# Two transformer blocks: three banks for scores, and projections and turned maxima in the rings of scores and maxima

### What is the reference?

```python
def attn(x):                                  # first block
    q, k, v = heads(x @ Wq.T + bq), heads(x @ Wk.T + bk), heads(x @ Wv.T + bv)
    w = softmax(einsum('bshd,bzhd->bhsz', q, k) / sqrt(8))
    return einsum('bhsz,bzhd->bshd', w, v).reshape(b, s, 128) @ Wo.T + bo

def ffn(x):                                   # second block
    q, k, v = heads(Wq, bq), heads(Wk, bk), heads(Wv, bv)
    q = (q / norm(q) + query_embedding) * softplus(temperature)
    h = softmax(q @ k.T / sqrt(8)) @ v        # by head
    gates = softmax(h @ Wr.T + br); sw = softmax(h @ Ws.T + bs)
    gate = 2 * sw[0] * (sw[0] + sw[1]) + 2 * sw[1] * 3 * sum(top3(gates))
    return (h * gate) @ Wp.T + bp

x = x + attn(layernorm(x))
x = x + ffn(layernorm(x))
```

### What was edited?

XB is gone and its bank is the third bank of ST. Every use of ST (scores and the extras t, q, n, k, read by ScalarE) and of MX (maxima, the turned maxima and the extras v, y, r, z, read by VectorE) is numbered in order, and one semaphore for each ring, `st_taken` and `mx_taken`, says how many have been read. An extra is read in the step in which it is made, behind that step's exponentials or maxima; before, ScalarE read it in the next step, behind the second exponential. For the second block's K, ScalarE now writes a float32 copy KT from the bank and from that the first bf16 part, and GpSimd subtracts the two; before, ScalarE wrote the bf16 part from the bank and VectorE subtracted from the bank. The second bf16 part of K is made 12 steps behind the projection (before: 2). The last eleven steps use the three banks of ST for scores.

```diff
+ACT_KINDS, DVE_KINDS = ("t", "q", "n", "k"), ("v", "y", "r", "z")
+SCORE_BANKS = 3
+ST_USE, MX_USE = {}, {}
+
+
+def _number_banks():
+
+    def rows_of(pm, qt):
+        for hh in range(2):
+            MX_USE["row", pm, qt, hh] = len(MX_USE)
+
+    for qt in range(TILES):
+        rows_of(0, qt)
+    MX_USE["turn", 0] = len(MX_USE)
+    for qt in range(FIRST_AHEAD):
+        rows_of(1, qt)
+    for p in range(ALL_PAIRS):
+        for s in range(TILES):
+            if s == TURN_STEP and p + 1 < ALL_PAIRS:
+                MX_USE["turn", p + 1] = len(MX_USE)
+            for ahead, qt in due(p, s):
+                if p + ahead < ALL_PAIRS:
+                    rows_of(p + ahead, qt)
+            for j in range(4):
+                ST_USE["score", p, s, j] = len(ST_USE)
+            for extra in extra_at(p, s):
+                use = ST_USE if extra[0] in ACT_KINDS else MX_USE
+                use[extra] = len(use)
+
...
-        ST = ctx.enter_context(nc.psum_tensor("ST", [128, 2, HALF], F32))
+        ST = ctx.enter_context(nc.psum_tensor("ST", [128, SCORE_BANKS, HALF], F32))
         MX = ctx.enter_context(nc.psum_tensor("MX", [128, 2, 2 * HALF], F32))
         PV = ctx.enter_context(nc.psum_tensor("PV", [128, HALF], F32))
-        XB = ctx.enter_context(nc.psum_tensor("XB", [128, HALF], F32))
...
-        wide_bank = [ST[:, 0, :], ST[:, 1, :], MX[:, 0, 0:HALF], MX[:, 0, HALF:]]
+
...
-        def wide(p, s):
-
-            return (p, s) >= (ALL_PAIRS - 2, TURN_STEP)
-
-        def score_bank(p, s, j):
-            return wide_bank[j] if wide(p, s) else ST[:, j % 2, :]
+        def st_bank(use):
+            return ST[:, use % SCORE_BANKS, :]
+
+        def mx_bank(use):
+            return MX[:, use % 2, 0:HALF]
...
+                use = MX_USE["row", pm, qt, hh]
                 if kh == 0:
-                    wait(pe, mx_taken, 2 * TILES * pm + 2 * qt + hh - 1)
+                    wait(pe, mx_taken, use - 1)
...
-                done = nc.tensor.matmul(MX[:, hh, here], STQ[rows, pm % BUFS, qt * 128:(qt + 1) * 128],
+                done = nc.tensor.matmul(MX[:, use % 2, here], STQ[rows, pm % BUFS, qt * 128:(qt + 1) * 128],
...
             def turn_maxima(pm):
 
-                pe.wait_ge(mx_taken, 2 * TILES * pm + 2 * TILES)
-                wait_read(last_tile(pm - 1, TURN_STEP, turning=True), pm)
-                nc.tensor.transpose(XB[0:2 * TILES, 0:128], NM[:, pm % 2, :], w["ident"]).then_inc(xb_full, 1)
+                use = MX_USE["turn", pm]
+                pe.wait_ge(mx_taken, max(use - 1, MX_USE["row", pm, TILES - 1, 1] + 1))
+                nc.tensor.transpose(mx_bank(use)[0:2 * TILES, 0:128], NM[:, pm % 2, :], w["ident"]).then_inc(mx_ready, 1)
+
+            def extra(kind, g, n):
+
+                if kind in ACT_KINDS:
+                    use = ST_USE[kind, g, n]
+                    pe.wait_ge(st_taken, use - SCORE_BANKS + 1)
+                    tile(kind, g, n, st_bank(use)).then_inc(st_ready, 1)
+                else:
+                    use = MX_USE[kind, g, n]
+                    pe.wait_ge(mx_taken, use - 1)
+                    tile(kind, g, n, mx_bank(use)).then_inc(mx_ready, 1)
 
             def scores(p, s, j):
 
                 u, half, hh = p % BUFS, j % 2, 1 - j // 2
                 rows = slice(HEAD_ROWS * hh, HEAD_ROWS * (hh + 1))
-                n = 4 * TILES * p + 4 * s + j
-                if not wide(p, s):
-                    wait(pe, exp_done, n - 1)
-                elif wide(*later(p, s, -1)):
-                    pe.wait_ge(exp_done, n - 3)
-                elif j < 2:
-                    pe.wait_ge(exp_done, n - 1)
-                nc.tensor.matmul(score_bank(p, s, j), STK[rows, u, s * 128:(s + 1) * 128],
+                use = ST_USE["score", p, s, j]
+                wait(pe, st_taken, use - SCORE_BANKS + 1)
+                nc.tensor.matmul(st_bank(use), STK[rows, u, s * 128:(s + 1) * 128],
                                  STQ[rows, u, half * HALF:(half + 1) * HALF],
                                  start=True, stop=True).then_inc(st_ready, 1)
...
                 if part == 0:
-                    pe.wait_ge(exp_done, 4 * TILES * p + 4 * s + 4)
+                    pe.wait_ge(st_taken, ST_USE["score", p, s, 3] + 1)
...
                     for kind, g, n in extra_at(p, s):
-                        wait_read(last_tile(p, s), p + 1 + (s >= TURN_STEP))
-                        tile(kind, g, n, XB[:, :]).then_inc(xb_full, 1)
+                        extra(kind, g, n)
...
                     for j in range(4):
-                        n = 4 * step + j
-                        act.wait_ge(st_ready, n + 1)
+                        use = ST_USE["score", p, s, j]
+                        act.wait_ge(st_ready, use + 1)
                         if j == 0:
                             wait(act, pv_done, step - 1)
-                        nc.scalar.activation(PT[:, s % 2, j, :], score_bank(p, s, j), ACT.Exp)\
-                          .then_inc(exp_done, 1)
-                        if s == 0 and j == 3 and p > 0:
-                            copy_out(p - 1)
-                        if j == 1:
-
-                            for name, g, n, use in at_step(act_reads, p, s):
-                                act_extra(name, g, n, use)
+                        nc.scalar.activation(PT[:, s % 2, j, :], st_bank(use), ACT.Exp).then_inc(st_taken, 1)
+                    if s == 0 and p > 0:
+                        copy_out(p - 1)
+                    for kind, g, n in extra_at(p, s):
+                        if kind in ACT_KINDS:
+                            take_extra(kind, g, n)
                     for name, g, n in at_step(act_follow, p, s):
-                        act_extra(name, g, n)
+                        follow(name, g, n)
...
+            def take_extra(kind, g, n):
+
+                use = ST_USE[kind, g, n]
                 here = slice(n * HALF, (n + 1) * HALF)
-                layer = 1 if g < B else 2
-                if use is not None:
-                    act.wait_ge(xb_full, use + 1)
+                src = st_bank(use)
+                act.wait_ge(st_ready, use + 1)
+                if kind == "t":
+                    last = nc.scalar.copy(XNT[:, here], src)
+                elif kind == "q":
+                    if n == 0:
+                        act.wait_ge(main_stored, MAIN * (g - 1))
+                        act.wait_ge(rest_stored, REST * (g - 1))
+                    last = nc.scalar.activation(QT[:, here], src, ACT.Identity, bias=col["bq2"])
+                elif kind == "n":
+                    wait(act, rn_ready, 2 * (g - B))
+                    last = nc.scalar.copy(N2[:, :], src[:, 0:TILES * H])
+                else:
+                    act.wait_ge(k_rest, 2 * g)
+                    last = nc.scalar.activation(KT[:, here], src, ACT.Identity, bias=col["bk2"])
+                last.then_inc(st_taken, 1)
...
+                    nc.scalar.activation(SQ[:, here], QT[:, here], ACT.Square).then_inc(sq_act, 1)
+                elif name == "k first":
+                    act_taken(act, "k", g, n)
+                    nc.scalar.copy(KB[:, 2, here], KT[:, here]).then_inc(k_first, 1)
+                elif name == "gates":
...
-            act_reads, act_follow = {}, {}
+            act_follow = {}
             for (p, s), (kind, g, n) in sorted(EXTRA.items()):
-                if kind in ("t", "q", "k", "n"):
-                    act_reads.setdefault(later(p, s, 1), []).append((kind, g, n, xb_use(p, s)))
                 if kind == "k":
-                    act_follow.setdefault(later(p, s, 2), []).append(("k second", g, n))
+                    act_follow.setdefault(later(p, s, 0), []).append(("k first", g, n))
+                    act_follow.setdefault(later(p, s, K_SECOND), []).append(("k second", g, n))
...
-                    dve.wait_ge(mx_ready, 2 * TILES * pm + 2 * qt + hh + 1)
+                    use = MX_USE["row", pm, qt, hh]
+                    dve.wait_ge(mx_ready, use + 1)
                     c = hh * TILES + qt
-                    nc.vector.tensor_reduce(NM[:, pm % 2, c:c + 1], MX[:, hh, :], AX.X, ALU.max, negate=True)\
+                    nc.vector.tensor_reduce(NM[:, pm % 2, c:c + 1], MX[:, use % 2, :], AX.X, ALU.max, negate=True)\
...
-            def split_maxima(pm, use):
-
-                u = pm % 2
-                dve.wait_ge(xb_full, use + 1)
+            def split_maxima(pm):
+
+                u, use = pm % 2, MX_USE["turn", pm]
+                src = mx_bank(use)[0:2 * TILES, 0:128]
+                dve.wait_ge(mx_ready, use + 1)
                 wait(dve, ld_m[u], 64 * (pm // 2))
-                nc.vector.tensor_copy(NB[:, u, 0, :], XB[0:2 * TILES, 0:128]).then_inc(nm_first, 1)
+                nc.vector.tensor_copy(NB[:, u, 0, :], src).then_inc(nm_first, 1)
                 dve.wait_ge(nm_first, pm + 1)
-                nc.vector.tensor_tensor(NB[:, u, 1, :], XB[0:2 * TILES, 0:128], NB[:, u, 0, :], ALU.subtract)\
```

(142 more changed lines are left out.)

65 lines of the change are left out of this document (18 added, 47 removed).

### What did one profiled run look like?

How to read it: one execution, slowest core, us unless ns; L and a number is a source line. 1 busy time by engine, 2 the same in 40 slices (tenths; PEclk the granted TensorE clock), 3 DMA queues, 4 the chain that set the end, 5 groups by cost and what they waited for, 6 DMA issues and landing times.

```text
span 771.1 us, 16016 instructions
## 1 busy us (share of the span) xinstructions
PE 707.6 (92%) x6500; PEld 222.0 (29%) x6500; DVE 687.5 (89%) x800; ACT 606.5 (79%) x1128; POOL 140.4 (18%) x115
## 2 busy tenths in 40 slices
PE   4489989999999899999999899999999999999993
PEld 2222222222222323332222323332222222222322
DVE  4887989999999787999999897899999999999577
ACT  4445868888888577788889677888888888888890
POOL 3464000000001133761000121944000110000000
PEclk9688999999999899999999999999999999999997
DMA  3505000000001100023001200005000210000020
GB/s 100 176 29 185 26 26 22 23 21 21 22 24 56 56 27 11 16 76 139 27 26 57 57 23 4 26 26 190 26 26 26 81 31 23 20 23 17 6 80 28
DMA packets 22061, 36.20 MB, mean 47 GB/s; under 512 B 5192, under 2 KB 9320, under 8 KB 21988
## 3 DMA queue, kind: packets, MB, share of 16 engines
q1 hardware_dynamic: 18068, 22.14, 9.3%
q0 software_dynamic: 3920, 13.04, 5.1%
HBM read 18.60 MB, written 16.11 MB: 45 GB/s over the span
## 4 chain that ended last, share of the span: by engine, by line
PE 57%; ACT 23%; DVE 13%; issue 5%; POOL 2%; DVEq 0%; POOLq 0%; ACTq 0%
PE ST L473 25%; PE PV L488 22%; ACT PT L632 20%; DVE NM L759 8%; ACT E L647 2%; PE MX L417 2%; PE XB L540 1%; PE PV L447 1%; PE XB L460 1%; DVE stats L833 1%; PE XB L565 1%; PE MX L473 1%; PE ST L537 1%; POOL ONN L1086 1%; PE XB L545 1%
## 5 line engine op out<-in xcount | busy, mean ns | idle before, releaser
L759 DVE TENSOR_REDUCE NM<-MX 128x1 f32<-128x1024 f32 x512 | 610.0, 1218 | 40.4 <-PE MX L417 31.3
L632 ACT ACTIVATE PT<-ST 128x512 f32<-128x512 f32 x1002 | 544.9, 596 | 116.4 <-PE ST L473 90.9
L417 PE MATMUL MX<-STK,STQ 62*128 62x512 bf16 x1024 | 354.4, 393 | 15.0 <-DVE NM L759 8.8
L473 PE MATMUL ST<-STQ,STK 64*128 64x512 bf16 x1002 | 349.4, 387 | 10.9 <-ACT PT L632 1.1
L488 PE MATMUL PV<-PT,VA 128*32 128x256 f32 x4096 | 328.8, 393 | 6.4 <-ACT E L647 6.4
L473 PEld LDWEIGHTS ST<-STQ,STK 64*128 64x128 bf16 x1002 | 88.7, 93 | 302.8 <-ACT PT L632 267.6
L488 PEld LDWEIGHTS PV<-PT,VA 128*32 128x32 f32 x4096 | 81.7, 108 | 141.1 <-issue 135.6
L417 PEld LDWEIGHTS MX<-STK,STQ 62*128 62x128 bf16 x1024 | 88.9, 93 | 29.0 <-DVE NM L759 20.2
L1073 POOL DMA_DIRECT2D ON<-head_sums x6 | 3.3, 549 | 305.7 <-DMA head_sums<-E 170.0
L1042 POOL TENSOR_TENSOR RN<-N,half_neg 128x64 f32<-128x64 f32 x4 | 42.2, 10559 | 31.5 <-ACT N L680 31.5
L647 ACT COPY E<-PV 128x512 f32<-128x512 f32 x32 | 18.8, 587 | 1.7 <-PE PV L488 1.7
(11 more groups left out here) (140 smaller groups left out, 289.2 us busy)
## 6 DMA issues: line engine op xcount, KB each, us to landing
STQ<-q_parts SPq DMA_DIRECT2D x62, 96.0 KB
STK<-k_parts SPq DMA_DIRECT2D x62, 96.0 KB
q_parts<-QB POOLq DMA_DIRECT2D x9, 256.0 KB, 2.9
q_parts<-QB POOLq DMA_DIRECT2D x3, 768.0 KB, 4.7
k_parts<-KB POOLq DMA_DIRECT2D x9, 256.0 KB, 3.0
k_parts<-KB POOLq DMA_DIRECT2D x3, 768.0 KB, 5.8
head_sums<-E SPq DMA_DIRECT2D x124, 18.0 KB
STQ<-NB SPq DMA_DIRECT2D x128, 2.0 KB
```

Of the source, the lines that this page charges most:

```text
L417: done = nc.tensor.matmul(MX[:, hh, here], STQ[rows, pm % BUFS, qt * 128:(qt + 1) * 128], STK[rows, pm % BUFS, here], start=True, stop=True)
L473: nc.tensor.matmul(score_bank(p, s, j), STK[rows, u, s * 128:(s + 1) * 128], STQ[rows, u, half * HALF:(half + 1) * HALF], start=True, stop ...
L632: nc.scalar.activation(PT[:, s % 2, j, :], score_bank(p, s, j), ACT.Exp)\
L759: nc.vector.tensor_reduce(NM[:, pm % 2, c:c + 1], MX[:, hh, :], AX.X, ALU.max, negate=True)\
```

### What were the times without the change?

| | |
|---|---|
| median of 3 runs | 771.68 us (768.98 to 771.83) |
| profiled execution | 772.91 us, span in the trace 771.1 us |
| PE (TensorE) busy | 707.6 us, 92% |
| DVE (VectorE) busy | 687.5 us, 89% |
| ACT (ScalarE) busy | 606.5 us, 79% |
| POOL (GpSimd) busy | 140.4 us, 18% |
| granted TensorE clock, mean | 0.97 of full speed |
| chain that ended last, by engine | PE 57%, ACT 23%, DVE 13%, issue 5%, POOL 2% |

### Faster or slower?

The kernel now needs 3.0% less time.

The kernel after the change takes 747.28 us (median of 4 runs, 746.12 to 748.31) against 771.09 us: 0.9695 of the time before, with an interval of 0.9668 to 0.9722. The profiled execution's span fell from 771.1 to 744.6 us: 26.5 us, 2.7 more than the medians.

The account below looks back on a forecast made before the run. The prediction took the TensorE-ScalarE loop over two score banks as the bound, then VectorE's 2.30 us step with three. Its terms, 29 + 4 - 8 - 2 = 23 us saved, gave 749 us, range 738 to 765.

Parts of the forecast that it names:

- Before, the loop between TensorE and ScalarE sets the pace, and VectorE only seems full: Stretches without projections: four exponentials (2.30 us) and a 0.15 us score wait make the 2.46 us step; VectorE follows.
- With three banks the step falls to VectorE's floor: Steady steps: a third score bank hides the value products, so a step falls by 0.16 us to VectorE's 2.30 us.
- The turn, which now takes a slot in the ring of maxima, costs 8 us, 0.25 us a pair: At each turn, the next row fills only behind the last reduction: up to 0.25 us idle, 31 times, 8 us.
- The steady steps gain 29 us, 0.16 us in six steps of eight: Of 244 steps with maxima, 183 gain 0.16 us each, 29 us; VectorE already catches up in those behind a turn.
- The steps with projections give back 4 us: Projection steps, where VectorE waits 0.94 us for maxima, may give back 0.3 us in 14 steps, 4 us.
- The extra copies of K cost 2 us: ScalarE's added copies of K, made for the split that moves to GpSimd, cost 2 us.
- The rival: 1.23 us is VectorE's true cost, the bank gains nothing, turns and copies cost 10 us: 781 us; slower given 0.09.

### Why was the prediction right?

The prediction gave 749 us, in 738 to 765, and the kernel takes 747.3 us, 3.1% less than before. **Main cause: the third score bank.** With the bank alone taken out of the new kernel, and all else of the change kept, it took 795.1 us: the bank is worth 48 us, and with two banks the rest of the change costs about 25.

1. *Before, the loop between TensorE and ScalarE sets the pace, and VectorE only seems full.* Right. With VectorE's reductions in the kernel before halved (690 instead of 1218 ns) a pair without projections stayed at 20.05 us. With the value products cut to half their columns, and still two banks, it fell to 18.61 us: the products between the scores were what two banks could not hide. That TensorE merely had too much to do is ruled out by the bank alone: with the same products a pair of the new kernel takes 20.61 us on two banks and 19.19 us on three. The Trainium skill says in Perfetto Trace Analysis, section Matmuls, that independent groups should rotate through banks so that reading one overlaps the next group; this case agrees (48 us for the third bank), and adds that two banks didn't suffice where other products stand between the groups.

2. *With three banks the step falls to VectorE's floor.* Right. In the new kernel a pair takes 19.19 us, the reductions start 1.13 us apart, and halving them there brought the pair to 18.51 us. The floor had been read as 1.15 us, from four reductions in 4.59 us; the tail of the last counts once, so that stretch gave (4.59 - 1.22) / 3 = 1.12 us. For this the Trainium skill, in Vector Engine (DVE) Microarchitecture Reference, section Measured stream behaviour on trn2, has 1.0417 ns a column and about 75 ns an instruction once queued, for built-in operations with one or two sources, by which 1024 columns are an estimated 1.14 us; the trace agrees with 1.13 us for these reductions.

3. *The turn, which now takes a slot in the ring of maxima, costs 8 us, 0.25 us a pair.* Right for the new kernel. There VectorE's first reduction starts 0.49 us behind the start of its subtraction where it was 0.21 us: 0.28 us a pair. With short value products, which leave TensorE time to spare, a pair takes 18.89 us in the new kernel and 18.61 us in the kernel before, again 0.28 us. In the full new kernel the slot couldn't be taken out, since no bank is left to put the turn in. What the prediction did not count is what the slot does to the other consumer: TensorE, standing at the next row's maxima, holds back the scores queued behind them. With two banks this matters: moving the turned maxima into an idle bank took the pair from 20.61 to 20.05 us and the kernel from 795.1 to 778.6 us, 0.56 us a pair. With the slot the second score behind a turn started 0.65 us after the first instead of 0.23, and ScalarE stood for 0.50 us in the middle of a step where it ran on without the slot. The Trainium skill states in PSUM — Partial Sum Buffer, section Engine vs sequencer instructions, that matmuls start and complete in program order; the trace agrees (the held score started 0.01 us behind the maxima product that had waited). With three banks ScalarE still waits around the turn, 0.50 us at most, but it no longer sets the pace.

4. *The steady steps gain 29 us, 0.16 us in six steps of eight.* Too small, and a cost was left out. With the turn in a bank of its own and no wait left, VectorE's own pace is 18.61 us a pair (short value products, kernel before). That is 1.44 us below 20.05, where the prediction had 0.96: its floor was read too high, and the steps behind a turn gain as well (nine reductions there took 10.73 us and take 10.28). Left out was a second stop in each pair, where the maxima come late because TensorE waits for ScalarE's copy of PV; the kernel before had it too. Between 18.89 us, without this stop, and 19.19 us it costs 0.30 us. So a plain pair gained 1.44 - 0.28 - 0.30 = 0.86 us, beside the prediction's 0.96 - 0.25 = 0.71. That two misses offset each other in part is luck: the sum was better than its terms.

5. *The steps with projections give back 4 us.* Partly. Steps with a projection that took 3.51 us take 3.28, but the pairs with projections as a whole gained 4.2 us for the first sequence and lost 0.7 us for the second. With two score banks and the turn set apart, the second and third of these four pairs rose from 23.66 to 25.42 and from 26.86 to 27.87 us, so the rearrangement of the projections costs there, and the third bank pays for that too. Whether the shared ring or the new order of reading costs it was not tested.

6. *The extra copies of K cost 2 us.* Not tested alone. ScalarE's busy time rose by 2.7 us; whether that reached the end stays open.

The rival, that 1.23 us is VectorE's true cost and the kernel ends at 781 us, is refuted by points 1 and 2.

### What carries over to other kernels?

An engine at 89% busy whose neighbours wait for each other may be following them: compare the starts of its instructions in a stretch where it has fallen behind with those in the steady stretch before calling it the bound. Where an in-order engine feeds two consumers in turn, a ring needs enough banks to hide what stands between two feeds, and a rare use put into a tight ring can cost both consumers, not only its reader (0.56 us each time with two score banks, 0.28 with three). A change that frees a bank by sharing others is two changes: price them apart. Here the sharing cost 25 us on two score banks, and the third bank then gave back 48.

### What did the hardware show beyond expectation?

Below VectorE lies TensorE, close by: with the reductions halved in the new kernel the pair stops at 18.51 us, TensorE's sixteen half steps of 1.11 us (each two scores, two maxima products and eight value products), 0.31 us for a turn and 0.49 us for its wait for ScalarE's copy, though ScalarE's own work would allow about 18.1 us (eight times 2.19 us and 0.59 us). So after this change the two bounds are only 0.7 us a pair apart.
